# Delta rule: decays on GpSimd in the Gram stage, solves on VectorE alone, W/U stores from buffers of their own, chain fades as diagonal products

**Profiler page.** The page is one execution under the profiler, slowest core; times in us unless marked ns, Lnnn a source line. Parts: engine busy times, 40 slices in busy tenths (PEclk is TensorE's granted clock), DMA queues, the critical chain, the costliest instruction groups (busy, mean ns, idle before and its releaser), DMA issues. The chain is left out here.

```text
span 4893.6 us, 113349 instructions
## 1 busy us (share of the span) xinstructions
PE 3650.4 (75%) x37077; PEld 1961.0 (40%) x37079; DVE 2668.7 (55%) x5646; ACT 2171.7 (44%) x4523; POOL 1175.6 (24%) x2238
## 2 busy tenths in 40 slices
PE   6699999999999995505959444702655589599999
PEld 3233333333333332403636322601544456344478
DVE  5688888888888884801212365585135444334433
ACT  0177777777777784302424212301434322153322
POOL 3422122122122110272000462073421133211000
PEclk8799999999999997757979776555855599799999
DMA  1310000000000002043353332333522200130053
GB/s 46 142 70 0 0 0 0 1 0 0 0 0 0 1 1 81 26 143 99 122 172 120 91 120 86 122 92 115 185 77 58 77 23 0 62 136 2 9 201 126
DMA packets 262813, 319.44 MB, mean 65 GB/s; under 512 B 34145, under 2 KB 183905, under 8 KB 262625
## 3 DMA queue, kind: packets, MB, share of 16 engines
q1 hardware_dynamic: 250336, 283.90, 18.3%
q0 software_dynamic: 12288, 33.57, 2.1%
HBM read 181.59 MB, written 135.79 MB: 65 GB/s over the span
## 5 line engine op out<-in xcount | busy, mean ns | idle before, releaser
L800 DVE TENSOR_REDUCE att_maxes<-att_ps_m 128x1 f32<-128x512 f32 x2048 | 1287.7, 684 | 304.0 <-PE att_ps_m L659 302.6
L764 ACT ACTIVATE att_prob<-att_ps_s 128x512 f32<-128x512 f32 x2048 | 1061.3, 604 | 322.7 <-PE att_ps_s L669 312.9
L669 PE MATMUL att_ps_s<-att_q_t,att_k_t 99*128 99x512 bf16 x2048 | 778.6, 381 | 22.5 <-ACT att_prob L764 14.2
L659 PE MATMUL att_ps_m<-att_k_t,att_q_t 96*128 96x512 bf16 x2048 | 788.0, 385 | 2.2 <-DVE att_maxes L800 0.2
L680 PE MATMUL att_ps_o<-att_prob,att_v_h 128*32 128x512 f32 x4096 | 566.3, 604 | 0.1
L659 PEld LDWEIGHTS att_ps_m<-att_k_t,att_q_t 96*128 96x128 bf16 x2048 | 199.0, 97 | 635.4 <-DVE att_maxes L800 512.6
L1368 DVE TENSOR_TENSOR experts_h<-experts_gs,experts_ps_g 128x128 f32<-128x128 f32 x192 | 55.2, 288 | 530.4 <-ACT experts_gs L1349 481.8
L573 POOL CAST att_max_parts<-att_neg_max 128x4 bf16<-128x4 f32 x128 | 24.6, 192 | 1220.2 <-DVE att_neg_max L807 1220.2
L669 PEld LDWEIGHTS att_ps_s<-att_q_t,att_k_t 99*128 99x128 bf16 x2048 | 199.3, 98 | 246.1 <-ACT att_prob L764 54.1
L1321 PE MATMUL experts_ps_g<-w_gu,experts_x_t 128*128 x768 | 223.4, 414 | 54.9 <-issue 35.7
L1584 PE MATMUL comb_ps_p<-comb_w_s,comb_h_t 128*128 128x512 f32 (+1 forms) x256 | 110.8, 595 | 130.0 <-DVE comb_pr L1539 121.3
(11 more groups left out here) (346 smaller groups left out, 6330.2 us busy)
## 6 DMA issues: line engine op xcount, KB each, us to landing
slots_x<-zeros SPq DMA_DIRECT2D x97, 256.0 KB, 3.5
experts_xs<-slots_x SPq DMA_DIRECT2D x48, 512.0 KB
slots_y<-experts_y SPq DMA_DIRECT2D x48, 512.0 KB
logits_t<-sstat_logit SPq DMA_DIRECT2D x64, 256.0 KB
xf_t<-logits_t SPq DMA_DIRECT2D x8, 2048.0 KB
proj<-comb_pr SPq DMA_DIRECT2D x8, 1600.0 KB
mix_pr<-proj SPq DMA_DIRECT2D x32, 400.0 KB
w_d<-in_L_ffn_wd SPq DMA_DIRECT2D x2, 4096.0 KB
```

The lines of the kernel that those rows point to most:

```text
L659: pe.matmul(ps_m[bank(p, i)][:, :], q_t[0:PAIRS, p, tile * P:(tile + 1) * P], k_t[0:PAIRS, p, c * W:(c + 1) * W], start=True, stop=True).t ...
L669: pe.matmul(ps_s[bank(p, i)][:, :], k_t[0:ROWS, p, tile * P:(tile + 1) * P], q_t[0:ROWS, p, chunk * W:(chunk + 1) * W], start=True, stop=T ...
L764: nc.scalar.activation(prob[:, i % (RING * GK), :], ps_s[bank(p, i)][:, :], ACT.Exp, scale=SCALE).then_inc(expd.sem, 1)
L800: v.tensor_reduce(maxes[:, p, tile, c:c + 1], ps_m[bank(p, i)][:, :], X, ALU.max).then_inc(reduced.sem, 1)
```

**Timings so far.**

| | us |
|---|---|
| median of 3 runs (lowest, highest) | 4901.06 (4900.46, 4902.9) |
| the profiled execution, its own time | 4895.31 |
| its span in the profile | 4893.6 |

**Task.**

```python
def step(Sst, inp):
    q_t, k_t, v_t, b_t, g_t = inp
    Sst = Sst * g_t[..., None, None]
    kS = jnp.einsum('bhk,bhkv->bhv', k_t, Sst)
    Sst = Sst + b_t[..., None, None] * jnp.einsum('bhk,bhv->bhkv', k_t, v_t - kS)
    o_t = jnp.einsum('bhk,bhkv->bhv', q_t, Sst)
    return (Sst, o_t)
_, out = jax.lax.scan(step, S0, (qt, kt, vt, bt, gt))
```

**Patch.**

1. **Gram and lanes.** GpSimd forms the decays of all four rounds in the Gram stage, where it had no work, with a second array `gains` (the same decays in the order t, j, times beta). Loads of the gates and stores of the factors move to Gram's SP queue. The lanes stage keeps no instruction on ACT or GpSimd: DVE multiplies the products by `gains` and `decay` in place and solves. The solve's multiply reads `gains[:, r, t, :, 0:t]`, j contiguous; its sum negates.
2. **Mix.** W/U stores come from buffers of their own (`u_y`, and `k_out` with four in place of two); DVE copies U's first part there (`keep_u`). SP's stores come five tiles after the load in place of three.
3. **Chain.** PE adds the faded state itself: a product of a diagonal matrix (`fade`, formed by POOL once a round) and the state, which the K product then adds to. DVE needs one instruction for a sequence in place of two, ACT none; ACT's queue issues the loads of U.

The diff, cut to what the prediction speaks of:

```diff
 # phase_gram, SP
+            for b in range(B):
+                sp.dma_start(bg[:, b, :, :], proj[b * S:(b + 1) * S, 3 * D:PW].rearrange("(n t) c -> n t c", t=CL)).then_inc(bg_in, 16)
...
             staged(sp, NT, load, idle, store)
+            for b in range(B):
+                sp.wait_ge(facs.sem, facs.at(2 * b + 1))
+                sp.dma_start(factors[b * S:(b + 1) * S].rearrange("(n t) a h -> n (t a h)", t=CL),
+                             fac[:, b].rearrange("q t a h -> q (t a h)")).then_inc(fac_out, 16)
...
 # phase_gram, GpSimd
+            pool.memset(decay[:, :, :, :, :], 0.0).then_inc(cleared, 1)
+            pool.memset(gains[:, :, :, :, :], 0.0).then_inc(cleared, 1)
...
+                for t in range(1, CL):
+                    if t > 1:
+                        pool.wait_ge(decays.sem, decays.at(r, 2 * (t - 1)))
+                    pool.tensor_tensor(decay[:, r, 0:t, :, t], decay[:, r, 0:t, :, t - 1],
+                                       g[:, p, :, t].unsqueeze(1).to_broadcast([P, t, HR]), ALU.mult).then_inc(decays.sem, 1)
+                    pool.tensor_tensor(gains[:, r, t, :, 0:t], gains[:, r, t - 1, :, 0:t],
+                                       g[:, p, :, t].unsqueeze(2).to_broadcast([P, HR, t]), ALU.mult).then_inc(decays.sem, 1)
...
 # phase_lanes, DVE
-                v.wait_ge(a_negs.sem, a_negs.at(r))
+                v.wait_ge(landed.sems[p], landed.at(r, p))
                 v.wait_ge(stored.sems[p], stored.before(r, p))
+                for a, scale in ((0, gains), (1, decay)):
+                    two = scale[:, r].rearrange("q j (r h) t -> q j r (h t)", r=2)
+                    v.tensor_tensor(two, g_in[:, p, :, :, a, :], two, ALU.mult).then_inc(sums.sem, 1)
+                v.wait_ge(sums.sem, sums.at(r))
...
-                                    a_neg[:, p, 0:t, :, t].rearrange("q j h -> q h j").unsqueeze(1).to_broadcast([P, t, HR, t]),
+                    v.tensor_tensor(terms, t_t[:, p, 0:t, :, 0:t], gains[:, r, t, :, 0:t].unsqueeze(1).to_broadcast([P, t, HR, t]),
                                     ALU.mult).then_inc(t_ts.sem, 1)
                     v.wait_ge(t_ts.sem, t_ts.at(r, 2 * t - 1))
-                    v.tensor_reduce(t_t[:, p, 0:t, :, t], terms, X, ALU.add).then_inc(t_ts.sem, 1)
+                    v.tensor_reduce(t_t[:, p, 0:t, :, t], terms, X, ALU.add, negate=True).then_inc(t_ts.sem, 1)
...
 # phase_mix, SP and DVE
             def store(t, p):
+                sp.wait_ge(u_kept.sem, u_kept.at(t))
+                hold(sp, gate)
                 sp.wait_ge(y_kept.sem, y_kept.at(t))
...
-            staged(sp, NT, load, idle, idle, store, unroll=LOADS)
+            staged(sp, NT, load, idle, idle, idle, idle, store, unroll=LOADS)
...
+            def keep_u(t, p):
+                v.wait_ge(x_kept.sem, x_kept.at(t))
+                v.wait_ge(stored.sems[p], stored.before(t, p))
+                v.tensor_copy(u_y[:, p, 0, :, :], nat[:, p % 2, 1, :, :]).then_inc(u_kept.sem, 1)
...
-            staged(v, NT, keep_y)
+            staged(v, NT, keep_u, keep_y, unroll=LOADS)
...
 # phase_chain, ACT, GpSimd, PE and DVE
+                for s in range(SETS):
+                    b, half = divmod(s, KD)
+                    rows = u_o.rearrange("(n t) a x -> n t a x", t=CL)[bass.ds(t * CB + b * NCB, CB)]
+                    for a in range(2):
+                        act.dma_start(u_in[32 * s + CL * a:32 * s + CL * (a + 1), p, :, :],
+                                      rows[:, :, a, half * P:(half + 1) * P].rearrange("n t x -> t n x")).then_inc(u_landed.sems[p], 32)
...
-                    pool.tensor_copy(gam[:, p, s, :], gam_col[:, half, own]).then_inc(fetched.sem, 1)
+                    pool.tensor_tensor(fade[:, p, s, :, :], eye[:, :].unsqueeze(1).to_broadcast([P, CB, 32]),
+                                       gam_col[:, half, own].unsqueeze(2).to_broadcast([P, CB, 32]), ALU.mult).then_inc(fetched.sem, 1)
...
+                        for s in range(KD * b, KD * b + KD):
+                            for j in range(4):
+                                own = slice(32 * j, 32 * j + 32)
+                                mm = pe.matmul(ps_u[own, s, 0:32], fade[own, p, s, c, :], state[own, c % 2, s, :, :].rearrange("q e d -> q (e d)"),
+                                               start=True, stop=False, skip_group_check=True)
+                        mm.then_inc(faded[b].sem, 1)
                     for b in range(B):
                         pe.wait_ge(us[b].sem, us[b].at(t, c + 1))
+                        pe.wait_ge(faded[b].sem, faded[b].at(t, c + 1))
...
-                        v.wait_ge(fades[b].sem, fades[b].at(t, KD * (c + 1)))
-                        for e in range(2):
-                            v.scalar_tensor_tensor(state[:, 1 - c % 2, sets, e, :], ps_u[:, sets, HD * e:HD * (e + 1)], halves[:, e:e + 1],
-                                                   faded[:, sets, e, :], ALU.mult, ALU.add).then_inc(states[b].sem, 1)
+                        v.tensor_tensor(state[:, 1 - c % 2, sets, :, :].rearrange("q s e d -> q s (e d)"), ps_u[:, sets, 0:32],
+                                        own_half[:, :, :].rearrange("q e d -> q (e d)").unsqueeze(1).to_broadcast([P, KD, 32]),
+                                        ALU.mult).then_inc(states[b].sem, 1)
```

More of the change, by code:

```diff
@@ L1651, in phase_gram @@
         stored = ph.transfers("stored")
+        bg_in = ph.sem("bg_in")
+        cleared = ph.sem("cleared")
+        gates = ph.steps("gates", 4)
+        decays = ph.steps("decays", 2 * (CL - 1))
+        decayed = ph.steps("decayed", 2)
+        facs = ph.steps("facs", 4)
+        fac_out = ph.sem("fac_out")
         block = ph.block()
@@ L1789, in _ @@
                 s.prime(sp)
-            for b in range(B):
-                sp.dma_start(bg[:, b, :, :], proj[b * S:(b + 1) * S, 3 * D:PW].rearrange("(n t) c -> n t c", t=CL)).then_inc(bg_in, 16)
             def load(r):
                 p = r % 2
-                sp.wait_ge(p_ts.sem, p_ts.before(r))
+                sp.wait_ge(sums.sem, sums.before(r))
                 sp.dma_start(g_in[:, p].rearrange("q t r a x -> q t (r a x)"),
@@ L1816, in _ @@
                 sp.wait_ge(stored.sems[r % 2], stored.at(r, r % 2))
[L1817 to L1874, removed]
@@ L1929, in phase_mix @@
         x_kept = ph.steps("x_kept", 2)
+        u_kept = ph.steps("u_kept")
         seconds = ph.steps("seconds")
@@ L2137, in phase_chain @@
         k_us = [ph.steps(f"k_us{b}", CB) for b in range(B)]
-        fades = [ph.steps(f"fades{b}", KD * CB) for b in range(B)]
-        states = [ph.steps(f"states{b}", 2 * CB) for b in range(B)]
+        faded = [ph.steps(f"faded{b}", CB) for b in range(B)]
+        states = [ph.steps(f"states{b}", CB) for b in range(B)]
         stored = ph.transfers("stored", SETS)
@@ L2147, in _ @@
         def _(sp):
-            for s in (landed, stored):
+            for s in (k_landed, stored):
                 s.prime(sp)
-            sp.wait_ge(cleared, 2)
+            sp.wait_ge(cleared, 7)
             def load(t, p):
@@ L2157, in load @@
                     b, half = divmod(s, KD)
-                    own = bass.ds(t * CB + b * NCB, CB)
-                    cols = slice(half * P, (half + 1) * P)
-                    rows = u_o.rearrange("(n t) a x -> n t a x", t=CL)[own]
-                    for a in range(2):
-                        sp.dma_start(u_in[32 * s + CL * a:32 * s + CL * (a + 1), p, :, :],
-                                     rows[:, :, a, cols].rearrange("n t x -> t n x")).then_inc(landed.sems[p], 32)
                     sp.dma_start(k_in[32 * s:32 * s + CL, p, :, :],
-                                 k_end.rearrange("(n t) x -> n t x", t=CL)[own][:, :, cols].rearrange("n t x -> t n x")).then_inc(landed.sems[p], 32)
+                                 k_end.rearrange("(n t) x -> n t x", t=CL)[bass.ds(t * CB + b * NCB, CB)][:, :, half * P:(half + 1) * P].rearrange("n t x -> t n x")).then_inc(k_landed.sems[p], 32)
             def store(t, p):
@@ L2177, in _, with load @@
                 sp.wait_ge(stored.sems[t % 2], stored.at(t, t % 2))
+        @block.scalar
+        def _(act):
+            u_landed.prime(act)
+            def load(t, p):
+                for b in range(B):
+                    act.wait_ge(us[b].sem, us[b].before(t))
+                    hold(act, gate)
+                for s in range(SETS):
[4 more added lines that the diff above has]
+                                      rows[:, :, a, half * P:(half + 1) * P].rearrange("n t x -> t n x")).then_inc(u_landed.sems[p], 32)
+            staged(act, N, load)
         @block.gpsimd
@@ L2187, in fetch @@
                     pool.wait_ge(k_us[b].sem, k_us[b].before(t))
-                    pool.wait_ge(fades[b].sem, fades[b].before(t))
                 hold(pool, gate)
@@ L2223, in chunks @@
                                 mm = pe.matmul(ps_u[32 * j:32 * j + 32, s, 0:32], k_in[own, p, c, cols], u[own, p, c, cols],
```

(31 more changed lines are left out.)

124 lines of the change are left out of this document (75 added, 49 removed).

**Outcome.** The kernel now needs 3.2% less time.

The median of the changed kernel is 4743.92 us, that of the kernel before in the same series 4900.76: a ratio of 0.968, with an interval of 0.967 to 0.969. The profiled execution took 4744.94 (span 4743.2), 150.4 less than that of before.

A forecast was written before the change was run, and what follows sets the result against it. No engine was full: queue loops bound mix, SP's DMA issue the chain, and DVE and GpSimd held each other up in lanes. Terms 5 - 53 - 49 - 53 = -150 from the median 4901.1 gave 4751, range 4698 to 4820.

The forecast's parts named there:

- The sum: Whole kernel: the four stages' terms, 5 - 53 - 49 - 53, give -150 us, for a median of 4751.
- Gram, +5: Gram stage: gate loads ahead of the first tile load +4, stores of factors at the end +1; GpSimd's work hidden.
- the rival that it outlasts Gram: Gram stage: GpSimd's work takes half as long again, 165 against 145 us, total 4771; chance 0.03.
- Lanes, -53: Lanes stage: earlier first solve -14, contiguous input and shorter solves -38, no factors behind the last store -1; -26 to -56.
- the rival that it costs nothing: Lanes stage: the input's step costs nothing, so the solve keeps 33.3 us, total 4775; chance 0.08.
- Mix, -49: Mix stage: three tiles a trip through the queues, spacing 4.2 us in place of 5.77; -64 to 0.
- what I called next: Mix stage: the next limit after the trip, SP's own turn of five DMAs, 3.7 us with the added wait.
- the half microsecond that I added for queueing: Mix stage: four limits close together queue behind one another, so 4.2 us a tile taken, of 3.7 to 5.77.
- the rival of 5.5 us a tile: Mix stage: PE stays at 1.2 GHz or loads land later as DMA fills, total 4791; chance 0.15.
- the 5 us estimated by that rule: Mix stage: the DVE copy waits up to one GpSimd instruction a tile, a third showing: 5 us less gain.
- Chain, -53: Chain stage: step 1.85 us, round 7.5 in place of 9.1, start 2 us earlier; -70 to +9.
- Slower, code that does not stay: Chain loop: PE's longer code, 1,536 a pass, read anew each pass, 183 us more, total 4934; chance 0.04.

The follow-up runs named there:

- l1: Changed kernel with the gains kept in the decays' layout, so the solve's multiply reads its second input with a 512-byte step again: 4769.6 us, lanes 165.7.
- lags 3 and 4: Changed kernel with mix's W/U stores three or four tiles behind their loads in place of five: 4896.7 us (mix 303.4) and 4771.8 us (mix 177.2).
- c1: Changed kernel with the chain's eight U loads back on SP's queue, fades still on TensorE: 4790.2 us, chain 306.2.

**Why the prediction was right, and where its steps missed.**

- **The sum.** 150 was predicted, the profiled executions differ by 150.4. That closeness is partly luck: the stages gave 10 us more than the sum, and stages that no edit touches took 9.5 of it back. The 5.8 us that I added to reach the median did not recur after the change (the profiled run lies 1.0 above its median), which makes the other 7 us.
- **Gram, +5: held.** The first turn comes 3.4 us later (6.4 into the stage against 3.0), and with the stores of factors the end, from the last store of `gram` to the next stage, is 1.4 longer. GpSimd's work is done 87 us into the stage, at 3135.9, not 110: I priced its small copies at 0.51 and they took 0.29, and the two series 11 us a round, not 14.4. It has room, and the rival that it outlasts Gram fell.
- **Lanes, -53: the mechanism held, a size was off.** The start came as worked out (13.3 us against 13.4; the load 8.8 against 8.5, the products 2.28 each against 2.45). The step of the input was taken at 0.59 ns an element, from another stage's contiguous product; the same multiply shows 3.23 - 2.03 = 1.20 us on 1,800, 0.67 ns, and a solve got 33.3 - 26.3 = 7.0 us shorter, not 5.9. l1 puts 27 us on the step alone, so the rival that it costs nothing fell. The other parts of the 59 us no run tested; they are read from the rows: 14.5 from the earlier start, and 9.8 for each of the first three solves of before, by which they outlasted the last one, which had GpSimd idle (the earlier trace rows show the two engines holding each other up); 13.5 go back to the products at the head of three more rounds.
- **Mix, -49: the sign and the loop held, the trip did not.** I took "a trip no longer than before, 11.5"; lags 3 and 4 show 9.4 to 9.7. Three tiles in that are 3.2, so what I called next holds the tile: SP's turn, worked out as 3.7 and measured as 3.76, and the half microsecond that I added for queueing was too much. PE went to the higher clock as expected (PEclk 1.00 in the middle), and the rival of 5.5 us a tile fell.
- **The copy `keep_u`.** Its 32 durations have a least value of 293 ns, a median of 294 and a largest of 711; the mean of 343 makes 1.6 us over the stage. The Trainium skill (Advanced Engine Details and Errata, VectorE Performance Modes) says that such a copy can use the port that VectorE shares with GpSimd, and that the two then block each other. The trace agrees where they meet, which is seldom, so that the 5 us estimated by that rule did not come: five of the copies began inside a GpSimd product and took 0.38 to 0.71 us, each to some 0.15 us past that product's end, as here:

```profile
3375.95 0.62 POOL L1994 TENSOR_TENSOR mix_k_v<-mix_pr,mix_b_gam 128x256 f32<-128x256 f32 x1
3376.01 0.71 DVE L2093 COPY mix_u_y<-mix_nat 128x256 f32<-128x256 f32 x1 [2.15 <-ACT mix_nat L2071]
```

The others fell into GpSimd's pauses or the very end of a product, as the copy at 3405.76, between 3405.49 and 3406.97.

- **Chain, -53: the total held, two sizes cancelled.** The step is 1.70, not 1.85, which made the round 7.1 and not 7.5 (four steps are 6.8; once in two rounds, at the loop's edge, PE sits 0.47 us by itself). Before it was 9.03 on the mean, not 9.1. The start gave part of the gain back: the first store comes 18.6 us in (17.7 before), where I had it 2 earlier, and the first two rounds take 23.6 against 22.1, with one stall more. Two queues' issues did run side by side: the same 16 DMAs took 9.0 a round on SP alone (c1). SP is idle nearly half of a round (two groups of four in 1.8 to 2.0 us each, of 7.1), not a fifth.
- **Slower, code that does not stay: fell.** In both profiles of the changed kernel every stall by itself of over a microsecond lies in the first loop pass, and a pass of 1,536 loads and products has none after it. There are five where I reckoned with six, and before there were four, not three. The Trainium skill (Advanced Engine Details and Errata, Sequencer and Instruction Queues) gives TensorE's store of instructions as 128 KB, in which by my estimate 2,048 fit; the trace agrees so far as 1,536 stay.

**What to carry to other kernels.**

Where one queue issues loads and stores in a written order, work out which earlier load a load stands behind, and how many tiles go by in that trip: a place more or less in the order was worth 29 to 126 us here, and with the new buffers and their copy but SP's old order the stage took 303 us, against 203 before. A shorter step pays only once the queue that feeds it is shorter than the round, so price both together. Lay out the operand that an inner multiply rereads so that it is contiguous, even if another engine must write it twice.

**What was not expected of the hardware.**

The attention stage, the same code in all kernels, ended at 1909.0 us before and at 1914.9 to 1920.1 in the changed kernel and most variants, 1908.0 without ScalarE code in the chain, and 1930.0 and 1933.1 with the k_end store on ScalarE. The longest of these carry waits of ScalarE of up to 4.0 us, 14 times, put down to nothing that the profile shows; the lag-4 kernel, whose edit is on SP alone, has such waits too (14 times, 22.8 us in all, attention to 1920.1). Extra instructions on ScalarE did not move it; the cause was not settled. A difference of 10 us between two programs should thus be read by stage before it is believed.
